# Relation products in four row groups, both node stages in another order

**Profiler page.** How to read it: one execution, slowest core, us unless ns; L and a number is a source line. 1 busy time by engine, 2 the same in 40 slices (tenths; PEclk the granted TensorE clock), 3 DMA queues, 4 the chain that set the end, 5 groups by cost and what they waited for, 6 DMA issues and landing times.

```text
span 2632.9 us, 44222 instructions
## 1 busy us (share of the span) xinstructions
PE 1690.7 (64%) x9043; PEld 1391.4 (53%) x9043; DVE 1634.4 (62%) x4059; ACT 964.7 (37%) x1604; POOL 1791.2 (68%) x1865
## 2 busy tenths in 40 slices
PE   1655466766676666667578366766766667676575
PEld 0432455655565555556444255655665556566454
DVE  6243666766667676766355576676667667666443
ACT  0333333434334433433355343343434434343231
POOL 4646677777777777777434777777777777777443
PEclk9988676776667667766699677676667767666655
DMA  5755788888888888887255698888888888887410
GB/s 141 214 199 203 216 250 241 241 255 243 241 249 244 251 237 245 248 241 207 68 207 206 192 264 243 240 253 243 242 242 257 241 245 247 249 250 227 130 30 14
DMA packets 622698, 569.81 MB, mean 216 GB/s; under 512 B 92749, under 2 KB 548765, under 8 KB 616102
## 3 DMA queue, kind: packets, MB, share of 16 engines
q0 software_dynamic: 91520, 269.32, 34.5%
q1 hardware_dynamic: 274866, 165.48, 21.9%
q10 hardware_dynamic: 256064, 132.72, 17.4%
HBM read 390.90 MB, written 191.20 MB: 221 GB/s over the span
## 4 chain that ended last, share of the span: by engine, by line
POOL 41%; issue 19%; PE 19%; DMA 7%; DVE 4%; SPq 3%; ACT 3%; ACTq 1%; POOLq 1%; DVEq 0%
POOL big L716 40%; PE ps L990 7%; DMA big<-line_table,slot_idx 5%; PE ps L847 4%; PE ps L827 2%; PE ps L944 1%; PE ps L779 1%; SPq L585 1%; PE ps L802 1%; DVE big L1596 1%; PE ps L932 1%; PE ps L930 1%; SPq L584 1%; PE ps L835 1%; DVE big L1642 1%
## 5 line engine op out<-in xcount | busy, mean ns | idle before, releaser
L716 POOL DMA_INDIRECT big<-line_table,slot_idx x1568 | 1507.3, 961 | 497.5 <-issue 463.4
L990 PE MATMUL ps<-big 128*128 128x136 f32 x3136 | 591.6, 371 | 306.1 <-DVE big L1642 260.9
L990 PEld LDWEIGHTS ps<-big 128*128 128x128 f32 x3136 | 573.9, 276 | 331.3 <-issue 331.3
L944 PE MATMUL ps<-big,small 128*128 128x128 f32 x3136 | 584.8, 346 | 128.0 <-DMA big<-q_table 75.6
L944 PEld LDWEIGHTS ps<-big,small 128*128 128x128 f32 x3136 | 510.2, 247 | 150.2 <-issue 115.4
L1596 DVE TENSOR_TENSOR big<-big,ps 128x512 f32<-128x512 f32 x392 | 268.0, 684 | 458.2 <-DMA big<-line_table,slot_idx 412.7
L1217 ACT ACTIVATE small<-ps 128x408 f32<-128x408 f32 x588 | 264.3, 471 | 684.8 <-PE ps L990 658.8
L1598 DVE TENSOR_REDUCE small<-big 128x32 f32<-128x512 f32 x392 | 268.9, 686 | 13.5
L1173 ACT ACTIVATE small<-small,part_minus 128x1024 f32<-128x1024 bf16 x196 | 223.7, 1141 | 118.2 <-ACT small L1203 62.5
L1642 DVE TENSOR_TENSOR big<-big,ps 128x512 f32<-128x512 f32 x392 | 242.2, 680 | 7.5 <-ACT small L1197 7.5
L1587 DVE TENSOR_TENSOR big<-iota_row,cols 128x512 f32<-128x512 f32 x392 | 246.4, 691 | 0.1
(11 more groups left out here) (223 smaller groups left out, 1642.4 us busy)
## 6 DMA issues: line engine op xcount, KB each, us to landing
big<-q_table SPq DMA_DIRECT2D x1274, 64.0 KB
row_table<-small ACTq DMA_DIRECT2D x196, 408.0 KB
small<-rel_rows SPq DMA_DIRECT2D x98, 512.0 KB
row_table<-small ACTq DMA_DIRECT2D x98, 272.0 KB
big<-line_table,slot_idx POOLq DMA_INDIRECT x1568
big<-q_table ACTq DMA_DIRECT2D x294, 64.0 KB
small<-reset_rows SPq DMA_DIRECT2D x196, 64.0 KB
small<-small SPq DMA_DIRECT2D x196, 8.5 KB
```

Of the source, the lines that this page charges most:

```text
L716: pool.indirect_dma_start(out=lines[:, e.b, t, :], out_offset=None, in_=line_table, in_offset=bass.IndirectOffsetOnAxis(ap=slot_idx[e.b][: ...
L944: mm = pe.matmul(bank(j % 2, P, t % QT * P, (t % QT + 1) * P), spread[:, t, :], window[e.u][:, t, :], start=True, stop=True)
L990: mm = pe.matmul(bank(2 + (UNITS * e.r + unit) % BANKS, P, at, at + SUMS), hot[e.u][:, t, :], lines[:, e.b, t, AT_SUMS:LINE], start=True, ...
```

**Starting point.**

| what | value |
|---|---|
| time, median of 3 (lowest to highest) | 2633.87 us (2630.26 to 2635.32) |
| profiled execution: its time / its span | 2634.8 us / 2632.9 us |
| busy share PE, DVE, ACT, POOL | 64%, 62%, 37%, 68% |
| mean granted TensorE clock | 0.717 |
| chain that ended last, by engine | POOL 41%, issue 19%, PE 19%, DMA 7%, DVE 4% |
| front, from the first slot scatter to the first edge gather | up to 243.4 us |
| middle, from the last edge gather of layer 0 to the first of layer 1 | 1247.3 to 1461.0 us |
| time outside the turns in which GpSimd issues line stores | 100.6 to 237.2 us, 1317.4 to 1454.7 us |

**Computes.**

```python
def gt_layer(x, src, dst, ntype, etype, Wk, Wq, Wv, Wa, pri, Watt, Wmsg, skip, g, b):
    k = typed_linear(x, ntype, Wk).reshape(n, H, HS)      # y = x @ W[type of the node]
    q = typed_linear(x, ntype, Wq).reshape(n, H, HS)
    v = typed_linear(x, ntype, Wv).reshape(n, H, HS)
    kw = rel_apply(k[src], etype, Watt)                   # per head and relation, 16 x 16
    a = (kw * q[dst]).sum(-1) * pri[:, etype].T / SQRT_D
    alpha = softmax of a over the edges of each dst
    m = rel_apply(v[src], etype, Wmsg)
    agg = segment_sum(alpha[..., None] * m, dst)
    out = silu(typed_linear(agg.reshape(n, HID), ntype, Wa))
    al = sigmoid(skip[ntype])[:, None]
    return layernorm(out * al + x * (1 - al)) * g + b

emb = gt_layer(...) for 2 layers, starting from x
return layernorm(x + emb @ Wff + bff)
```

**Change tried.** Relation matrices are blocks of 2 heads (32 rows) instead of 4 (64 rows): twice as many matmuls of half the columns. A PSUM bank holds keys and values of one pair of heads, both copying engines take keys and values of half the heads, and a tile's products wait for both copies of the tile before. In the middle stage, aggregates, flips, output products, gates and root steps are called at other places. In the front, embeddings are loaded per batch, nodes are numbered and placed in two halves, and the lines stored among the gathers begin in the second half; the count of the chunks is taken ahead of a scan, and ScalarE's weight loads wait for the destinations. The query product of a typed batch comes after its key and value products.

```diff
-ROWS_PE = 64
+ROWS_PE = 32
 PAIR = ROWS_PE // HS
...
-        def related_at(k):
-            return ps[:, 4 + 2 * k:6 + 2 * k, :].rearrange("p g (r d) -> p g r d", d=ROWS_PE)
+        def related_at(part):
+            return ps[:, 4 + 2 * part:6 + 2 * part, :].rearrange("p g (r d) -> p g r d", d=ROWS_PE)
+
+        def lines_at(j, part):
+            width = 2 * ROWS_PE
+            return (table_rows[j].rearrange("p r (k c) -> p (r k) c", k=2)[:, :, part * width:(part + 1) * width]
+                    .rearrange("p r (g d) -> p g r d", d=ROWS_PE))
...
-            sp.dma_start(emb_all[:, 0:BT, :], slot_rows[:, 0:BT, :]).then_inc(s_emb_in[0], 16)
-            sp.dma_start(emb_all[:, BT:TILES_N, :], slot_rows[:, BT:TILES_N, :]).then_inc(s_emb_in[1], 16)
+            for b in range(NBATCH):
+                tiles = slice(b * BT, (b + 1) * BT)
+                sp.dma_start(emb_all[:, tiles, :], slot_rows[:, tiles, :]).then_inc(s_emb_in[b], 16)
...
                 for t in range(TILES_N):
-                    if t == 12:
-                        pool.wait_ge(s_slot_node, 1)
+                    if t % BT == 0:
+                        pool.wait_ge(s_emb_in[t // BT], 16)
                     marks_gathered(t)
-                    more_lines(t >= 12 and t % 3 == 2)
-                more_lines(2)
-                pool.wait_ge(s_place, 1)
+                    if t == HALF_N:
+                        pool.wait_ge(s_slot_node, 2)
+                    more_lines(t >= HALF_N and t % 2)
                 pool.wait_ge(s_pad_out, 16 * PADS)
                 for t in range(TILES_N):
+                    if t % HALF_N == 0:
+                        pool.wait_ge(s_place, t // HALF_N + 1)
                     query_stored(0, t)
                     more_lines(t % 4 != 3)
...
+                products(0)
+                products(1)
                 if l > 0:
                     pe.wait_ge(s_ye, min(b + 2, NBATCH))
-                for j in range(BT):
...
+                products(2).then_inc(s_kv, 1)
...
-                for k, (ready, copied) in enumerate(((s_tk, s_tkc), (s_tv, s_tvc))):
-                    if n * BT + j > 0:
-                        pe.wait_ge(copied, n * BT + j)
-                    for group in range(P // ROWS_PE):
-                        rows = slice(group * ROWS_PE, (group + 1) * ROWS_PE)
-                        mm = pe.matmul(bank(4 + 2 * k + group, P, 0, RELS * ROWS_PE), kv_t[b % 2][rows, k, j * P:(j + 1) * P],
-                                       rel_mats[rows, k, :, :].rearrange("p r d -> p (r d)"), start=True, stop=True)
-                    mm.then_inc(ready, 1)
+                if n * BT + j > 0:
+                    pe.wait_ge(s_lca, n * BT + j)
+                    pe.wait_ge(s_lcd, n * BT + j)
+                for k in range(2):
+                    for pair in range(P // ROWS_PE):
+                        rows = slice(pair * ROWS_PE, (pair + 1) * ROWS_PE)
+                        at = bank(4 + pair, P, 0, 2 * RELS * ROWS_PE).rearrange("p (r k d) -> p r k d", k=2, d=ROWS_PE)[:, :, k, :]
+                        mm = pe.matmul(at, kv_t[b % 2][rows, k, j * P:(j + 1) * P], rel_mats[rows, k, :, :], start=True, stop=True)
+                mm.then_inc(s_lr, 1)
@@ TensorE, middle stage @@
                     related(l, b, 1)
+                    if b + 1 < NBATCH:
+                        flipped(l, b + 1)
+                    related(l, b, 2)
                     if b + 3 < NBATCH:
                         aggregates(o, b + 3, b + 2)
-                    related(l, b, 2)
-                    if b + 1 < NBATCH:
-                        flipped(l, b + 1)
+                    related(l, b, 3)
                     if b + 3 < NBATCH:
                         outputs(o, b + 3, b + 2)
-                    related(l, b, 3)
@@ ScalarE, middle stage @@
                         embedded(l, b + 1)
-                    keys(l, b, 0)
+                    if 0 < b < NBATCH - 2:
+                        gates(o, b + 2)
+                    lines_copied(l, b, 0)
+                    if b + 2 < NBATCH:
+                        rooted(o, b + 2)
                     if b + 1 < NBATCH:
                         typed(l, b + 1)
-                    keys(l, b, 1)
-                    if b + 2 < NBATCH:
-                        rooted(o, b + 2)
+                    lines_copied(l, b, 1)
+                    if b + 1 < NBATCH:
+                        flipped(l, b + 1)
+                    lines_copied(l, b, 2)
                     if b + 3 < NBATCH:
                         aggregates(o, b + 3)
-                    keys(l, b, 2)
-                    if b + 1 < NBATCH:
-                        flipped(l, b + 1)
-                    if b + 3 < NBATCH:
-                        gates(o, b + 3)
-                    keys(l, b, 3)
+                    lines_copied(l, b, 3)
@@ VectorE, front @@
-            dve.tensor_tensor_scan(cum, starts, starts, 0.0, ALU.add, ALU.max).then_inc(s_cum, 1)
             dve.wait_ge(s_chunk_sum, 1)
             dve.tensor_scalar(x_nodes_int[:, :, HID + 1], ps[:, 0, 0:ST], -1.0, 0.0, ALU.add, ALU.max).then_inc(s_chunk, 1)
+            dve.tensor_tensor_scan(cum, starts, starts, 0.0, ALU.add, ALU.max).then_inc(s_cum, 1)
...
                 for t in range(TILES_N):
-                    values(0, t // BT, t % BT)
-                    if t == 3:
+                    lines_copied(0, t // BT, t % BT)
+                    if t == 2:
+                        nodes_placed(0)
+                    if t == 4:
                         bases_spread()
                     if t == 7:
-                        nodes_placed()
+                        nodes_placed(1)
@@ VectorE, middle stage @@
-                    values(l, b, 0)
+                    lines_copied(l, b, 0)
                     if b + 2 < NBATCH:
                         mixes(o, b + 2)
-                    values(l, b, 1)
                     if b + 3 < NBATCH:
                         aggregates(o, b + 3)
-                    values(l, b, 2)
+                    lines_copied(l, b, 1)
                     if b + 2 < NBATCH:
                         embeddings(o, b + 2)
-                    values(l, b, 3)
+                    lines_copied(l, b, 2)
+                    lines_copied(l, b, 3)
```

More of the change, by code:

```diff
@@ L29 @@
 BN = BT * P
+HALF_N = TILES_N // 2
 ST = -(-NODES // P)
@@ L270, in build @@
         chunk_marks = big_arena.take([TILES_N, CHUNK, 3])
-        picked = big_arena.take([TILES_N, CHUNK])
-        taken = big_arena.take([TILES_N, CHUNK])
-        found = big_arena.take([TILES_N])
+        picked = big_arena.take([HALF_N, CHUNK])
+        taken = big_arena.take([HALF_N, CHUNK])
+        found = big_arena.take([HALF_N])
         place_f = big_arena.take([TILES_N, 2])
@@ L360, in build @@
         s_x_out = sem("input_in_slots")
-        s_emb_in = [sem(f"emb_in{b}") for b in range(2)]
+        s_emb_in = [sem(f"emb_in{b}") for b in range(NBATCH)]
         s_slot_node = sem("slot_nodes_ready")
@@ L386, in build @@
         s_bases = sem("bases_ready")
-        s_place_in = sem("edge_places_in")
+        s_place_in = [sem(f"edge_places_in{h}") for h in range(2)]
         s_place = sem("node_places_ready")
@@ L396, in build @@
         s_qc = sem("queries_copied")
[L397 to L400, removed]
+        s_lr = sem("lines_ready")
+        s_lca = sem("lines_copied_by_act")
+        s_lcd = sem("lines_copied_by_dve")
         s_t_out = [sem(f"lines_out{j}") for j in range(BT)]
@@ L664, in line_stored @@
                 n = l * TILES_N + t
-                pool.wait_ge(s_tkc, n + 1)
-                pool.wait_ge(s_tvc, n + 1)
+                pool.wait_ge(s_lca, n + 1)
+                pool.wait_ge(s_lcd, n + 1)
                 pool.indirect_dma_start(out=node_lines, out_offset=bass.IndirectOffsetOnAxis(ap=slot_node[:, t:t + 1], axis=0),
@@ L679, in marks_gathered @@
                                         in_=edge_places.rearrange("(k e) c -> k (e c)", e=CHUNK),
-                                        in_offset=bass.IndirectOffsetOnAxis(ap=emb_all[:, t, HID + 1:HID + 2].bitcast(I32), axis=0)).then_inc(s_place_in, 16)
+                                        in_offset=bass.IndirectOffsetOnAxis(ap=emb_all[:, t, HID + 1:HID + 2].bitcast(I32), axis=0)).then_inc(s_place_in[t // HALF_N], 16)
             def first_nodes_stored():
-                for b in range(2):
-                    pool.wait_ge(s_emb_in[b], 16)
                 pool.wait_ge(s_marks_out, 16)
@@ L807, in embedded @@
                 n = l * NBATCH + b
+                if l == 0:
+                    pe.wait_ge(s_emb_in[b], 16)
                 if l > 0:
@@ L820, in typed, with products @@
                     pe.wait_ge(s_qc, n)
+                of_tile = [ds(type_of(b, j), 1) for j in range(BT)]
+                def products(k):
+                    for j, w in enumerate(of_tile):
```

(74 more changed lines are left out.)

**Outcome.** The kernel now needs 0.56% more time.

The changed kernel takes 2649.1 us against 2633.9 us, a ratio of 1.0056 (95% interval 1.0039 to 1.0074): slower by 0.6% where 1.7% faster was forecast. One of its five executions was a slow one of 3389.1 us, which the ratio leaves out; the other four took 2645.0 to 2651.3 us. The profiled execution took 2645.2 us, its span 2643.4 us. The edge turns did not move: from the first edge gather of layer 0 to its last it was 1003.9 us before and 1002.2 us after.

| from the trace | before | after |
|---|---|---|
| first edge gather of layer 0 (end of the front) | 243.4 us | 247.5 us |
| last edge gather of layer 0 to first of layer 1 (middle) | 213.7 us | 222.8 us |

The account below looks back on a forecast made before the run. TensorE's relation products were taken to pace the middle, and GpSimd's gathers to bound the untouched edge turns. Savings of 25 (middle) + 9 + 11 + 2 (front) = 47 us of 2634 gave 2588 us, range 2569 to 2613.

Parts of the forecast that it names:

- Row groups, 4 us a batch in the middle: Middle stage: four overlapping row groups of 32 cut a tile's relation products from 2.2 to 1.1-1.3 us, some 4 us a batch.
- The new order, 16 to 16.5 us a batch: Middle stage: other products placed under most copies that tiles now wait for; a batch falls from 20.4 to 16-16.5 us.
- 5 us saved in the last three batches of the middle: End of the middle stage: some 5 us in all from its last three batches, beside 4 us in each of five.
- The front's early placing, 9 us: Front: placing by halves starts the first query early, but line 8's store still waits behind the second placing; only 9 us.
- early counts, 2 us: Front: earlier chunk counts and destinations give perhaps 2 us.
- The 11 us expected from the pace there: Front: faster products bring batches from 15.2 us towards GpSimd's own 12 us, about 2.5 us in each of four or five.
- The strongest way to slower, row groups that do not overlap: Relation products: without overlap a tile takes about 3.6 us with nothing alternating, time near 2670 us; slower given 0.05.

**Why the prediction was wrong.**

The forecast was 2588 us (2569 to 2613), 47 us faster; the kernel became 15 us slower. The main cause of the outcome is the new order of the typed products, which puts four type loads in a row on TensorE's sequencer; they take longer than the products queued ahead of them. With those products alone put back, the changed kernel takes 2626.4 us instead of 2649.1 us, and is 0.4% faster than the kernel before instead of 0.6% slower; put alone into the kernel before, the new typed products make it 0.6% slower, 2652.8 us; with all loads but one a stage and the address work taken away (all nodes taken as of one type in these products), the changed kernel takes 2597.3 us, 1.5% faster.

The loads cost twice. In a batch of the front TensorE stood idle for 3.76 us, and behind this gap its granted clock, 1.00 (2.4 GHz) in the products ahead of it, was 0.64 on average (2.4 and 1.2 GHz) over the 4.48 us of typed products. With the new typed products alone in the kernel before, a batch of the middle that followed a gap of 1.58 us kept a clock of 1.00 and took 2.94 us. So of the 3.0 us that the front batch lost (8.2 us against 5.2 us), an estimated 1.5 us (4.48 less 2.94) are the slower clock. The clock by itself does not order the runs: its mean over the execution is 0.705 in the changed kernel and 0.707 in the fastest run, the one at 2597.3 us.

The whole change splits by four kernels, each with one part more, as ratios to the kernel before:

| parts in | ratio | this part |
|---|---|---|
| row groups of 32 | 0.9960 | -10.5 us |
| and the new front | 0.9925 | -9.2 us |
| and the new order of the middle | 0.9960 | +9.2 us |
| and the new typed products (the whole change) | 1.0056 | +25.3 us |

(Differences of ratios times 2634 us; each ratio is uncertain by some 0.0017, so each difference by some 6 us. What a part is worth depends on what stands beside it: the new typed products cost 25.3 us as the last part and some 16 us alone in the kernel before.)

- **The step that failed: no term for the typed products.** The prediction took the rest of TensorE's batch as unchanged while the relation products shrank; it read matmul durations and not what TensorE's sequencer does between them. The sign was in the trace before: four groups of six matmuls (0.93 us each) with gaps of 0.09 to 0.71 us, which no other engine accounts for and which are gone in the run without the loads. Four loads in a row left gaps of 3.1 to 3.8 us in the last four batches of the front and 1.4 to 3.4 us in the middle, each with the typed products behind it at a granted clock of 0.60 to 0.67. That these products and their loads are the cause is shown by putting them back, putting them in alone and taking the loads away; the loads and the address work that goes with them were not told apart.
- **Row groups, 4 us a batch in the middle: right in mechanism, wrong in size.** The groups overlap: a tile's products went from 1.99 to 1.15 us, 16 records of 464 ns on average. But with the row groups alone the pace fell from 20.4 to some 18.2 us in the middle and from 15.2 to 14.5 us in the front. TensorE did not set the middle's pace by itself, as the prediction had it: of a batch of the middle before (20.4 us on the chain), the relation products of only three tiles were on the chain, 7.0 us, and ScalarE and VectorE held 3.9 us of it. Three tiles at 0.84 us less are 2.5 us, an estimate near the 2.2 us gained. In the front each tile now runs products, copy, products, copy in series, and VectorE's 1.24 us came onto the chain twice a batch. The prediction had named that wait and then took the new order to hide it. In the last four tiles of the middle of that run, where only products and copies were left, the granted clock was 0.50 (1.2 GHz), a tile's products took 2.09 us, and line stores came 3.6 us apart where they came 2.6 us apart before. The Trainium skill, "TensorEngine Tiling (Array Packing)", section "Performance Considerations", says that tiling speeds up TensorE and not the emptying of PSUM, so that the copy may become the bottleneck. The chain of the front agrees, with 1.15 us of products against 1.24 us of copy.
- **The new order, 16 to 16.5 us a batch: wrong.** The middle's pace was 20.1 us, the mean of four batches. Beside typed products as before, the order costs some 10 us rather than saving any (218.4 us for the middle against 208.2 us in the order of before). It took 14.3 us of waits for aggregates away, but the output products took 9.5 us more (their type loads now follow a tile that has waited), and the typed products waited 10.1 us for the late gates.
- **5 us saved in the last three batches of the middle: the opposite.** The last four took 65.2 us where they took 57.2 us, and that is nearly the whole loss of the middle. TensorE's granted clock was 1.00 there before (1397 to 1447 us) and 0.74 to 0.80 after (1400 to 1455 us); in the last three tiles it was 0.50, and a tile's products took 2.09 us instead of 1.15 us. How much of the 8 us is the clock, and how much the loads and the copies, no run separates.
- **The front's early placing, 9 us, and early counts, 2 us: borne out as far as the runs resolve it.** By the split the front gave 9.2 us, give or take 6; in the traces the first edge gather came 4.9 and 8.1 us earlier with the new front (typed products as before) than with the row groups alone. The stall for the line behind the second placing came where it was foreseen, 14.4 us long. No run changes the early counts alone; the first slot scatter went out at 29.2 us instead of 32.2 us. The 11 us expected from the pace there did not come while the type loads were in the way: the pace rose to 17.2 us a batch, and with the typed products alone put back it was 14.4 us, not 12, for the copies on the chain.
- **The strongest way to slower, row groups that do not overlap, did not happen**; the slower result came from elsewhere, so the 5% that the prediction gave to it rested on another mechanism.

**What to carry to other kernels.**

Cost a reordering by what the sequencer must do, not only by what the engine computes: a value that an engine loads into a register belongs under work that is already queued on that engine, one load at a time, and not behind a wait. Idle time that a profile lays to no other engine is where to look for it. Before a longer matmul is put down to its operands, compare the granted clock of the two stretches: here 4.48 us and 2.94 us were the same products at 0.64 and at 1.00. When products and copies that alternated over two buffers are joined under one wait, count products plus copy for each tile, as the chain of this front showed them.

**What the runs showed of the hardware.**

- Four type loads in a row, with the address work that goes with them, left 3.76 us of TensorE idle time ahead of the first product in a batch of the front, although 1.15 us of other products ran meanwhile. Spread out, one load under six matmuls of 0.93 us left gaps of 0.09 to 0.71 us.
- The granted clock fell behind most of such gaps. 24 records of typed products took 2.94 us at a clock of 1.00 (2.4 GHz), 4.48 us at a mean of 0.64, and 5.48 us at 0.50 (1.2 GHz); the last was a front batch of the kernel before with the new typed products alone, behind 2.99 us of idle time. It did not fall every time: a front batch of the same run behind 2.56 us of idle time kept 1.00 and took 2.94 us.
- An address worked out for each product did not show in the time of a batch: at a clock of 1.00 it took 2.94 us with it and 2.89 us with addresses worked out once a stage.
- Halving the rows and columns of a relation product (64 x 512 to 32 x 256) took a tile from 1.99 to 1.15 us at a granted clock of 1.00, a factor of 1.73, with twice as many records. At 0.50 the tile took 2.09 us.
